# Expert stages: four buffers for results and places, and a semaphore of their own for the down weights

**Profiler page.** How to read it: one execution, slowest core, us unless ns; L and a number is a source line. 1 busy time by engine, 2 the same in 40 slices (tenths; PEclk the granted TensorE clock), 3 DMA queues, 4 the chain that set the end, 5 groups by cost and what they waited for, 6 DMA issues and landing times. The chain is left out here.

```text
span 1531.8 us, 28899 instructions
## 1 busy us (share of the span) xinstructions
PE 1237.3 (81%) x7612; PEld 1002.2 (65%) x7612; DVE 1098.6 (72%) x3322; ACT 793.6 (52%) x1259; POOL 894.0 (58%) x718
## 2 busy tenths in 40 slices
PE   2666659888819999998888389999729999998885
PEld 1434346666618888887778156666528888888884
DVE  4999958887746666766776449998747666667774
ACT  4655446666504444444454289999414444445552
POOL 3656415888753666665555206777644666665554
PEclk9887769999958999999999679999659999999998
DMA  5000001112235666666776202222245666667773
GB/s 154 1 0 0 1 1 49 56 61 62 66 136 148 146 145 145 145 138 145 182 181 142 62 14 73 83 71 64 64 163 136 146 145 145 145 135 180 188 185 73
DMA packets 140419, 159.89 MB, mean 104 GB/s; under 512 B 28338, under 2 KB 103346, under 8 KB 140340
## 3 DMA queue, kind: packets, MB, share of 16 engines
q1 hardware_dynamic: 90820, 121.81, 27.1%
q0 software_dynamic: 49088, 35.95, 15.6%
q10 hardware_dynamic: 432, 1.20, 0.2%
HBM read 109.73 MB, written 49.17 MB: 104 GB/s over the span
## 5 line engine op out<-in xcount | busy, mean ns | idle before, releaser
L1123 ACT ACTIVATE experts_gelu<-bank,experts_b_bg 128x512 f32<-128x512 f32 (+1 forms) x376 | 214.2, 582 | 398.3 <-PE bank L1071 348.5
L1049 POOL DMA_INDIRECT residual_rows<-experts_y_tm,experts_places x142 | 229.5, 1616 | 169.9 <-DVE experts_y_tm L1166 103.7
L1049 POOL DMA_INDIRECT out<-experts_y_tm,experts_places x142 | 226.3, 1594 | 168.5 <-DVE experts_y_tm L1166 95.1
L1069 PE MATMUL bank<-experts_x_high,experts_w_up_high 128*128 128x512 f32 (+1 forms) x752 | 274.0, 364 | 31.8 <-DVE experts_hidden L1152 31.4
L1094 PE MATMUL bank<-experts_w_down,experts_hidden 128*128 128x128 f32 x2272 | 269.4, 275 | 1.6 <-issue 1.6
L1094 PEld LDWEIGHTS bank<-experts_w_down,experts_hidden 128*128 128x128 f32 x2272 | 265.3, 192 | 6.0 <-issue 1.9
L1152 DVE SCALAR_TENSOR_TENSOR experts_hidden<-bank,experts_b_bg,experts_gelu 128x512 f32<-128x512 f32 (+1 forms) x376 | 220.3, 615 | 64.3 <-ACT experts_gelu L1123 59.4
L1070 PE MATMUL bank<-experts_x_low,experts_w_up_high 128*128 128x512 f32 (+1 forms) x752 | 256.8, 341 | 0.0
L1071 PE MATMUL bank<-experts_x_high,experts_w_up_low 128*128 128x512 f32 (+1 forms) x752 | 256.0, 340 | 0.0
L1069 PEld LDWEIGHTS bank<-experts_x_high,experts_w_up_high 128*128 128x128 f32 x752 | 143.2, 190 | 56.9 <-DVE experts_hidden L1152 37.1
L1071 PEld LDWEIGHTS bank<-experts_x_high,experts_w_up_low 128*128 128x128 f32 x752 | 142.7, 190 | 17.8
(11 more groups left out here) (297 smaller groups left out, 2369.9 us busy)
## 6 DMA issues: line engine op xcount, KB each, us to landing
experts_w_up<-in_moe_up SPq DMA_DIRECT2D x94, 512.0 KB, 4.5
experts_w_down<-in_moe_down SPq DMA_DIRECT2D x94, 320.0 KB
experts_x_tm<-expert_rows_in SPq DMA_DIRECT2D x48, 264.0 KB, 4.1
experts_x_tm<-expert_rows_in SPq DMA_DIRECT2D x46, 132.0 KB, 3.9
expert_rows_in<-filler_rows SPq DMA_DIRECT2D x18, 264.0 KB, 2.3
residual<-in_x SPq DMA_DIRECT2D x16, 256.0 KB, 2.8
residual_rows<-residual SPq DMA_DIRECT2D x16, 256.0 KB, 2.3
residual<-residual_rows SPq DMA_DIRECT2D x16, 256.0 KB, 3.0
```

The source lines that it names most:

```text
L1049: pool.indirect_dma_start(res, bass.IndirectOffsetOnAxis(ap=ids[b][:, j:j + 1], axis=0), yt[b][:, j, :], None, compute_op=ALU.add).then_in ...
L1069: pe.matmul(out, lh, rh, start=True, stop=False)
L1123: act.activation(gl[c % 2][:, 0:n * P], psG[c % 2][:, 0:n * P], ACT.Gelu, bias=bu[b][:, HID + c:HID + c + 1]).then_inc(gelu_done, 1)
```

**Old kernel.**

| What | Before |
|---|---|
| time, median of 3 runs | 1538.02 us (1536.75 to 1540.9) |
| the profiled execution: time, span | 1533.62 us, 1531.8 us |
| TensorE matmul busy | 1237.3 us (81%) |
| VectorE busy | 1098.6 us (72%) |
| ScalarE busy | 793.6 us (52%) |
| GpSimd busy | 894.0 us (58%) |
| indirect stores of both expert stages | 229.5 + 226.3 us, some 1.6 us each |

**Task.**

```python
probs = softmax(einsum('bsd,ed->bse', x, router_w))
token_probs, probs_idx = top_k(probs, 2)          # 8 experts, 2 for each token
gates = sum(token_probs[..., None] * one_hot(probs_idx, 8), -2)
...
y = gelu(einsum('bsd,fd->bsf', x, wgw) + wgb)
h = y * (einsum('bsd,fd->bsf', x, w1w) + w1b)     # 512 hidden channels
out = einsum('bsf,df->bsd', h, w2w) + w2b
acc = acc + out * g[..., None]                    # summed over the experts
```

**Modification.** The results `yt` and their places `ids` get four buffers, so the loops go round by four tiles. VectorE's wait before it writes them is for the store of four tiles back; the wait for the store of two tiles back goes to GpSimd, ahead of the store. The down weights no longer share the biases' semaphore: Gelu and the hidden product wait for the biases alone, the down product and the bias for the down weights. The semaphores of the high parts are merged into one, and those of gate and up into one.

```diff
+def landed_before(h, n):
+    if isinstance(h, int):
+        return sum(tile_blocks(2 * k) * 16 for k in range(h))
+    return h * (n * 16) + (0 if n == T4 else BIG // 2 * (T4 - n) * 16)
...
-    lag_max = max(lag for lag, _ in parts)
-    head = (lag_max + 3) // 2 * 2
-    mid = BIG + (lag_max + 1) // 2 * 2
-    end = XTILES // 2 * 2
+    head = 8
+    mid = BIG + 8
+    end = XTILES // 4 * 4
...
-        with eng.Fori(first // 2, last // 2) as h:
-            for u in range(2):
+        with eng.Fori(first // 4, last // 4) as g:
+            for u in range(4):
                 for lag, part in parts:
                     k = u - lag
-                    part(h * 2 + k, k % 2, h + k // 2, blocks)
+                    part(g * 4 + k, k % 4, g * 2 + k // 2, blocks)
...
-        ids = [sb(f"places{b}", [P, T4], U32) for b in range(2)]
+        ids = [sb(f"places{q}", [P, T4], U32) for q in range(4)]
...
-        yt = [sb(f"y_tm{b}", [P, T4, P]) for b in range(2)]
+        yt = [sb(f"y_tm{q}", [P, T4, P]) for q in range(4)]
...
-                sp.dma_start(wd[b][:], src).then_inc(b_in[b], 16)
+                sp.dma_start(wd[b][:], src).then_inc(d_in[b], 16)
...
-            def store(i, b, h, n):
+            def store(i, q, h, n):
+                b = q % 2
+                if past(h, 1):
+                    pool.wait_ge(y_out[b], landed_before(h, n))
...
-                pe.wait_ge(b_in[b], h * 32 + 32)
+                pe.wait_ge(d_in[b], h * 16 + 16)
...
-                        act.wait_ge(b_in[b], h * 32 + 32)
+                        act.wait_ge(b_in[b], h * 16 + 16)
                     for c in chunks:
-                        act.wait_ge(gate_done, i * HID + c + 1)
+                        act.wait_ge(gate_up, i * (2 * HID) + 2 * c + 1)
...
-                dve.wait_ge(xh_ready, i + 1)
+                dve.wait_ge(high_ready, i * 2 + 2)
...
-                if past(h, 1):
+                if past(h, 2):
-                    dve.wait_ge(y_out[b], h * (n * 16) + (0 if n == T4 else BIG // 2 * (T4 - n) * 16))
-                dve.tensor_copy(ids[b][:, 0:n], pf[b][:, 0:n])
-                dve.tensor_tensor(yt[b][:, 0:n, :], yb[:, 0:n, :], gt[b][:, 0:n].unsqueeze(2).to_broadcast([P, n, P]), ALU.mult).then_inc(y_ready, 1)
+                    dve.wait_ge(y_out[b], landed_before(h - 1, n))
+                dve.tensor_copy(ids[q][:, 0:n], pf[b][:, 0:n])
+                dve.tensor_tensor(yt[q][:, 0:n, :], yb[:, 0:n, :], gt[b][:, 0:n].unsqueeze(2).to_broadcast([P, n, P]), ALU.mult).then_inc(y_ready, 1)
```

**Estimate beforehand.** The prediction took TensorE to bound the large tiles and its wait for the hidden product, 31.4 us over the kernel, to hold back the half tiles. Two thirds saved, 21 us, gave 1517 us, range 1501 to 1534.

**After the run.** The kernel now needs 1.4% less time.

| | before | after |
|---|---|---|
| time, median | 1539.29 us (1536.75 to 1540.9, 4 runs) | 1518.41 us (1516.02 to 1521.87, 4 runs) |
| ratio, 95% interval | | 0.9863 (0.9838 to 0.9888) |
| profiled execution: time, span | 1533.62, 1531.8 us | 1516.02, 1514.2 us |
| last large tile's bias to last half tile's, expert stage 1 | 697.91 to 842.39: 144.5 us | 698.00 to 827.84: 129.8 us |
| the same, stage 2 | 1378.93 to 1516.84: 137.9 us | 1367.70 to 1496.88: 129.2 us |

The kernel is faster by 1.4%, 21 us. "Bias" is VectorE's addition to the down product, the last step before a tile's result is written; large tiles have 512 rows, half tiles 256. The half tiles are shorter by 14.7 and 8.7 us. Part of that is handed back behind them: the stores now trail the last tile by 11 us in each stage, 7.4 us more than before over both stages.

The account below looks back on a forecast made before the run.

Parts of the forecast that it names:

- The large tiles give nothing: 512-row tiles of both expert stages: TensorE is never idle (50.00 of 50 us), so nothing gained elsewhere shows there.
- Two waits feed TensorE's wait for the hidden product: Half tiles from 1370 us: Gelu's 29.4 us for down weights and VectorE's 10.3 us for landings cost TensorE 11.3 us.
- Serial stores keep the tiles near 5.6 us: Half tiles where the expert changes: each store still waits for the one before, 6.07 us between landings, 0.43 us leaving.
- DMA engines 0.9 busy at 5.2 us a tile: Half tiles: the DMA engines, already 0.78 busy, would be about 0.9 busy at 5.2 us a tile.
- The crowding: All 46 half tiles: landings 1 us longer, stores setting 6.2 to 6.3 us, about 12 us added, 1550 us; slower 0.07.
- Merged semaphores and longer loops move nothing: Whole kernel: semaphores merged and loops unrolled by four move nothing on TensorE's path.

**Why the prediction was right, and where it was not.**

**The main cause.** In the 256-row tiles the kernel before was held by two rings, chains of waits that come back to their start with every tile, of about the same length. In one, a landing let VectorE write the next result and GpSimd store it, until the next landing: 6.07 us for a tile. In the other, the bias of one tile let the down weights of another load, and Gelu, the hidden product, the split of the up weights and the next bias stood behind that load because it shared the biases' semaphore: 1445.91 to 1452.18 us, 6.3 us for a tile. The change opens both: with four result buffers VectorE writes without waiting for the last stores, and with a semaphore of their own the down weights hold back only their own readers. With the four buffers alone the kernel took 1532.41 us and Gelu's wait for the down weights rose from 49.6 to 71.3 us; with the semaphore alone it took 1534.78 us and VectorE's wait for landings rose from 28.1 to 35.8 us; with both 1518.41 us, against 1539.3 us. The longer loops and merged semaphores alone took 1540.6 us, no change. From the last 512-row tile's bias to the issue of the last store, both stages together, the profiled executions took 297.4 us before, 296.0 us with the buffers alone, 298.5 us with the semaphore alone, 302.2 us with neither and 281.4 us with both. The kernel before and the one with neither part, the same in time, lie 4.8 us apart there, so that the 1.4 us less and 1.1 us more of one part alone show nothing and the 16.0 us of both do; where the 0.4% comes from that each part alone gained in the time stays open.

**One tile's stall, which the prediction did not single out.** 6.8 of the 14.7 us that the first stage's half tiles lost come from one tile just behind the change of tile size: its bias came 12.33 us after the one before, and comes 5.53 us after it now. With the four buffers alone it came after 7.52 us, with the semaphore alone after 13.03 us.

**"The large tiles give nothing": right.** TensorE was busy all the time there, and is (210.00 of 210 us).

**"Two waits feed TensorE's wait for the hidden product": right.** That wait, 31.2 of its 31.4 us in the half tiles, fell to 2.9 us. The prediction credited two thirds of the 31.4 us, 21 us, and the kernel gained 20.9 us. The two thirds were a guess, and the closeness is luck: nearly all of the wait went, but TensorE's wait for the rows grew by 9.5 us in the half tiles (11.5 to 21.0 us), and the stores trail the last tiles by 7.4 us more.

**"Serial stores keep the tiles near 5.6 us": right in place and size, but not alone.** The stores of half tiles now follow one another at 5.43 us in the first stage and 5.62 us in the second, before at 5.88 and 5.93 us. Over 22 tiles each that is 16.8 us, nearly the whole difference of the two profiled spans (17.6 us). TensorE is ahead of them: the last store is issued 11.3 and 11.1 us after the last bias, where it was 6.1 and 8.9 us.

**What the prediction left out: SyncE's queue.** It said nothing of the order of loads. There the load of the down weights waits for a bias ahead of the loads of the next up weights and rows (34.1 us in the second stage's half tiles, 42.0 us before), and this now lies on the chain of waits: TensorE's wait for the rows grew from 58.9 to 67.2 us over the kernel. With that load issued one step later, TensorE's wait for the rows in the half tiles fell from 21.0 us to none and its wait for the hidden product rose from 2.9 to 17.3 us; the tiles' stretches shrank by 7.5 us, and the time stayed at 1517.9 us, since the stores kept their pace of 5.44 and 5.60 us.

**"DMA engines 0.9 busy at 5.2 us a tile": not put to the test.** The tiles never came that fast. At 5.8 us a tile the engines were 0.82 busy, and 0.83 at 5.5 us a tile with the down weights loaded a step later; the rows landed in 3.9 us before and in 4.0 and 4.1 us in these two. The crowding that the prediction feared as the way to a slower kernel, with landings longer by 1 us, did not come: the stores of half tiles, which it would have slowed to 6.2 or 6.3 us a tile, went from 5.88 and 5.93 to 5.43 and 5.62 us.

**"Merged semaphores and longer loops move nothing": right.** Alone they gave 1.0007 (0.9985 to 1.0029) of the time before.

The Trainium skill, "Perfetto Trace Analysis", Optimization Strategy, says that a gap which repeats on the engine that should be saturated can mean too few buffers for the next tile. The trace agrees in part: TensorE waited for the hidden product 35 times in the 46 half tiles, 31.2 us; with twice the result buffers alone that was 15.1 us, but the wait for the rows rose from 11.5 to 20.9 us, and the kernel gained 0.44%.

The store that waits for the landing of the one before is there because both may add to one place. The Trainium skill, "DMA: Bandwidth & Descriptors", Rules for kernel authors, says that an accumulating DMA beside another access of the same bytes has to wait for the earlier one's semaphore; no run here took that wait away.

**What to carry to other kernels.**

Before a wait is priced, look for a second ring of the same length beside it: here each of two parts alone was worth 0.4% of the time and nothing that shows in the tiles it was made for, both together were worth 1.4%, and a trial of either one by itself would have sold it short. Measure such a part in the stretch where it acts as well as in the whole time, which other stages move too. Give each load the semaphore of its own first reader, or an early reader waits for bytes that only a later one needs (here Gelu, 49.6 us in the half tiles). When the buffers are deep enough that the compute engines run ahead, read the pace of the last stage (here stores that follow one another at 5.4 to 5.6 us) rather than the waits of the engines, since what they gain comes back as stores that trail at the end.

**What the runs showed of the hardware.**

One stall cost more than its wait. In the first stage of the kernel before, VectorE waited 5.61 us for a landing just behind the change from 512-row to 256-row tiles, and the bias came 12.33 us after the one before (710.37 to 722.70 us), 6.2 us more than the usual 6.1 us. The windows of the kernel before around it (stretch us, length; busy us and count of TensorE's matmuls, its weight loads, VectorE, ScalarE and GpSimd; granted clock, busy share of the DMA engines, GB/s):

```profile
710.00:716.00 6.00, 1.08 (x8) 0.65 (x6) 0.79 (x2) 1.92 (x4) 2.13 (x2) 0.87 0.96 212
716.00:722.00 6.00, 4.65 (x25) 4.65 (x26) 4.37 (x13) 0.95 (x2) 4.20 (x3) 0.56 0.28 32
```

TensorE made 8 matmuls in the first 6 us, and in the next 6 us its granted clock was 0.56 on average, near the lower of its two levels (1.2 of 2.4 GHz), so that 25 matmuls took 4.65 us of busy time. After the change the clock is 1.00 in both windows, with 47 and 45 matmuls.
